# Two chained quantised and split matmuls: a prologue of three interleaved row tiles, stores and late loads on GpSimd's queue

**Profile.** How to read it: one execution, slowest core, us unless ns; L and a number is a source line. 1 busy time by engine, 2 the same in 40 slices (tenths; PEclk the granted TensorE clock), 3 DMA queues, 4 the chain that set the end, 5 groups by cost and what they waited for, 6 DMA issues and landing times.

```text
span 991.1 us, 12169 instructions
## 1 busy us (share of the span) xinstructions
PE 941.7 (95%) x5256; PEld 505.6 (51%) x5280; DVE 411.8 (42%) x829; ACT 229.4 (23%) x192; POOL 2.3 (0%) x16
## 2 busy tenths in 40 slices
PE   1799999988999899999999999999999999999997
PEld 1344444433455555555555555555555555555554
DVE  6674676675676632241413224141322414132201
ACT  6666578574733000000000000000000000000000
POOL 0000000000000000000000000000000000000000
PEclk9999999999999999999999999999999999999999
DMA  9958997765744322223322222332222231121211
GB/s 367 421 232 294 419 370 277 247 219 211 303 168 133 128 43 85 43 85 88 79 89 44 85 43 85 88 79 89 43 85 43 86 85 38 48 43 43 43 43 43
DMA packets 76441, 135.25 MB, mean 136 GB/s; under 512 B 61824, under 2 KB 61824, under 8 KB 61824
## 3 DMA queue, kind: packets, MB, share of 16 engines
q1 hardware_dynamic: 74080, 117.64, 35.4%
q10 hardware_dynamic: 2304, 16.78, 4.1%
HBM read 90.36 MB, written 29.37 MB: 121 GB/s over the span
## 4 chain that ended last, share of the span: by engine, by line
PE 80%; DMA 8%; DVE 5%; ACT 4%; issue 2%; SPq 1%; ACTq 0%; DVEq 0%
PE bank L946 64%; PE bank L901 13%; DMA stage<-in_w 2%; DVE arena L656 2%; ACT arena L401 2%; DMA rows<-in_x 2%; DMA arena<-in_ctx 2%; PE bank L953 2%; ACT arena L419 1%; DMA h_scratch<-rows 1%; DMA stage<-in_ctx 1%; DVE bn L566 1%; PE bank L879 1%; DMA stage<-in_b_t 1%; DMA normed<-in_w 1%
## 5 line engine op out<-in xcount | busy, mean ns | idle before, releaser
L946 PE MATMUL bank<-arena,rows_T 128*128 128x416 f16 (+1 forms) x3840 | 686.9, 339 | 1.5 <-issue 1.0
L946 PEld LDWEIGHTS bank<-arena,rows_T 128*128 128x128 f16 x3840 | 369.5, 97 | 304.7 <-issue 9.6
L901 PE MATMUL bank<-arena,rows_T 128*128 128x512 bf16 x1000 | 227.9, 386 | 14.7 <-issue 4.8
L901 PEld LDWEIGHTS bank<-arena,rows_T 128*128 128x128 bf16 x1024 | 100.3, 99 | 136.0 <-issue 14.5
L724 DVE SCALAR_TENSOR_TENSOR rows<-bank,derived,rows 128x416 f32<-128x416 f32 (+2 forms) x80 | 48.4, 641 | 253.3 <-PE bank L953 253.2
L440 ACT ACTIVATE z_stack_T<-bank 96x128 fp32r<-96x128 f32 x16 | 4.4, 273 | 564.7 <-PE bank L960 564.7
L566 DVE BATCH_NORM_STATS2 bn<-rows 128x6 f32<-128x512 f32 x124 | 76.5, 680 | 12.4 <-DMA rows<-in_x 10.2
L690 DVE SCALAR_TENSOR_TENSOR route<-bank,derived,scal 128x4 f32<-128x4 f32 x16 | 3.5, 222 | 115.9 <-PE bank L946 115.8
L626 DVE SCALAR_TENSOR_TENSOR rows<-bank,derived,rows 128x512 f32<-128x512 f32 x60 | 44.4, 747 | 12.7 <-PE bank L901 12.7
L401 ACT ACTIVATE arena<-arena,scal,derived 128x2048 int16<-128x2048 f32 x22 | 45.0, 2082 | 5.0 <-DMA arena<-in_ctx 5.0
L666 DVE SCALAR_TENSOR_TENSOR halves<-normed,ln,halves 128x2048 f16<-128x2048 f32 x14 | 32.9, 2351 | 29.0 <-ACT halves L434 29.0
(11 more groups left out here) (85 smaller groups left out, 241.1 us busy)
## 6 DMA issues: line engine op xcount, KB each, us to landing
arena<-in_ctx SPq DMA_DIRECT2D x22, 1024.0 KB, 16.6
stage<-in_w SPq DMA_DIRECT2D x17, 1042.0 KB, 6.1
out<-rows ACTq DMA_DIRECT2D x16, 1024.0 KB, 3.9
rows<-in_x SPq DMA_DIRECT2D x15, 1024.0 KB, 9.8
rows<-h_scratch SPq DMA_DIRECT2D x12, 1024.0 KB, 4.8
h_scratch<-rows SPq DMA_DIRECT2D x11, 1024.0 KB, 8.4
stage<-in_ctx SPq DMA_DIRECT2D x10, 1024.0 KB, 9.5
normed<-in_w SPq DMA_DIRECT2D x7, 1042.0 KB, 6.2
```

Of the source, the lines that this page charges most:

```text
L901: mm = mmul(bk, q1T[:, t % 4, kt, :], Q(b, n, kt), start=(kt == 0), stop=(kt == KT - 1 and not slow), skip_group_check=slow)
L946: mm = mmul(bank[c][:, 0:b - a], YT[:, s % 2, yh, kt, :], W(kt, wh, a, b), start=(first and kt == kts[0] and yh == 0 and wh == 0), stop=False,
```

**Old kernel.**

| what | value |
| --- | --- |
| time, median of 3 runs | 993.45 us (990.23 to 996.5) |
| profiled execution's own time | 992.92 us |
| its span in the trace | 991.1 us |
| PE busy | 941.7 us (95%) |
| DVE busy | 411.8 us (42%) |
| ACT busy | 229.4 us (23%) |
| mean granted TensorE clock | 0.996 |
| longest chain: PE / DMA / DVE / ACT | 80% / 8% / 5% / 4% |
| PE's largest waits, by what ended them | VectorE's clip (line 619) 24.8 us in 6; issue 4.8 in 1; transposes copied out (line 631) 4.6 in 3; a context tile's clip (line 636) 2.2 in 3 |
| one load of a row tile / of a context tile, issue to landing (median) | 9.8 / 16.6 us |
| rounding of one context tile on ScalarE (line 401) | 2.08 us |
| DMA engines' mean busy share, 75 to 100, 100 to 125, 125 to 150 us | 0.83, 1.01, 0.96 |
| one store of h / of out | 8.4 / 3.9 us |

**Computes.**

```python
def _layernorm(x, axis=-1, eps=1e-05):
    m = jnp.mean(x, axis=axis, keepdims=True)
    v = jnp.var(x, axis=axis, keepdims=True)
    return (x - m) / jnp.sqrt(v + eps)

# x: (2, 1024, 2048), ctx_4096: (2, 2048, 2048), f32
def fake_quant(x, s, z):
    q = jnp.clip(jnp.round(x / s + z), 0.0, 255.0)
    return (q - z) * s
def xattn(x1, x2, x1_scale, x1_zp, x2_scale, x2_zp):
    return jnp.matmul(fake_quant(x1, x1_scale, x1_zp), fake_quant(x2, x2_scale, x2_zp))
def ffn(x, W_up, gate_w, expert_bias, lora_A, lora_B):   # 4 experts, rank 8
    logits = x_flat @ gate_w.T + expert_bias
    one_hot = jax.nn.one_hot(jnp.argmax(logits, axis=-1), 4)
    base_out = jnp.einsum('bth,oh->bto', x, W_up)        # W_up: 2048 x 2048
    z = jnp.einsum('nh,erh->ner', x_flat, lora_A)
    d = jnp.einsum('ner,ehr->neh', z, lora_B)
    return base_out + jnp.einsum('neh,ne->nh', d, one_hot).reshape(B, T, H)
h = x + jnp.tanh(g_xattn[0]) * xattn(_layernorm(x), ctx_4096, ...)
out = h + jnp.tanh(g_ffn[0]) * ffn(_layernorm(h), ...)
```

**Modification.** The prologue takes three row tiles through the first two chunks of columns, interleaved a quarter chunk (one context tile) at a time; then the fourth tile follows with both, and the remaining two chunks are done for tiles 0 and 1 and then for tiles 2 and 3. The first row tile is loaded in four parts, on which its moments wait one by one. The first transposes move into the body of the branch on the zero point's remainder, and a few small steps of VectorE move behind the second moments. The stores of h, the loads of row tiles 6 to 15 and the first reload of h are issued by GpSimd's queue; SyncE's has the context and then W without them in between. The order of W's absolute sums and of its high and low parts is another, the parts of the last eight wait for one chunk of the last row tile each rather than for all, stage 2's first products wait for the banks one by one, and the last row tile is stored in two parts. The lists of VectorE and ScalarE are put in the corresponding order (those of the prologue are not shown).

```diff
-    order = [(t, n) for n in range(NCH) for t in range(HEAD)] + [
+
+    order = [(t, n) for n in range(2) for t in range(LEAD)] + [(LEAD, 0), (LEAD, 1)] + [
+        (t, n) for a in (0, 2) for n in range(2, NCH) for t in (a, a + 1)] + [
         (t, n) for t in range(HEAD, TILES) for n in range(NCH)]
     place = {tn: g for g, tn in enumerate(order)}
...
+        loads = [u for u in range(2 * TILES) if not TILES <= u < TILES + KEEP]
+        by_pool = [u for u in range(SPARE + 1, TILES)] + [TILES + KEEP]
+
+        def count(u, among):
+            return 16 * sum(1 for v in among if v <= u and slot(v) == slot(u))
...
+        def former(u):
+
+            return max(v for v in range(u) if slot(v) == slot(u) and not TILES - KEEP <= v < TILES)
...
             sp.dma_start(sc[:, :], scal).then_inc(s_scal, 16)
-            row(0)
+            for i in range(3):
+                sp.dma_start(Xc(0, i * 512, (i + 1) * 512), x_t[0, :, i * 512:(i + 1) * 512]).then_inc(s_x0[i], 16)
+            sp.dma_start(Xc(0, 1536, D), x_t[0, :, 1536:D]).then_inc(s_x[0], 16)
+            row(1)
             ctx_tile(0)
-            row(1)
-            for c in range(1, 4):
+            ctx_tile(1)
+            row(2)
+            for c in range(2, 6):
                 ctx_tile(c)
-            row(2)
             row(3)
-            for c in range(4, 8):
+            ctx_tile(6)
+            ctx_tile(7)
+            for c in range(8, 14):
                 ctx_tile(c)
             row(4)
-            for c in range(8, 10):
+            ctx_tile(14)
+            ctx_tile(15)
+            row(5)
+            for c in range(16, CT):
                 ctx_tile(c)
...
+            for i in range(KT + 8):
                 load_w(i)
             sp.wait_ge(s_lo, 15)
             sp.dma_start(Braw, b_t).then_inc(s_braw, 16)
...
+            def row(u):
+                pool.wait_ge(*stored(former(u)))
+                if u >= TILES:
+                    pool.wait_ge(*stored(u - TILES - KEEP))
+                    src = h_t[u - TILES - KEEP]
+                else:
+                    src = x_t[u]
+                nc.gpsimd.dma_start(Xt(u), src).then_inc(s_xg[slot(u)], 16)
+
+            def store(t):
+                pool.wait_ge(s_epi, place[(t, NCH - 1)] + 1)
+                nc.gpsimd.dma_start(h_t[t], Xt(t)).then_inc(s_hg[slot(t)], 16)
+
+            store(0)
+            store(1)
+            row(6)
+            row(7)
+            store(2)
+            store(3)
+            row(8)
+            row(9)
+            store(4)
+            store(5)
+            row(10)
+            store(6)
+            for t in range(7, TILES - KEEP):
+                store(t)
+                row(t + 4)
+            row(TILES + KEEP)
             pool.wait_ge(s_pm, 1)
             nc.gpsimd.partition_all_reduce(V["PM"], V["pm"], P, bass.bass_isa.ReduceOp.max).then_inc(s_PM, 1)
...
                 if n >= HALF:
-                    act.wait_ge(s_mm, NCH * TILES)
+                    act.wait_ge(s_mm, place[(TILES - 1, (n - HALF) // 2)] + 1)
...
+            def store_last(c0, c1):
+
+                s = TILES - 1
+                u = TILES + s
+                a, b = max(CUT[c0] - EXT, 0), CUT[c1] - EXT
+                act.wait_ge(s_e2, 5 * s + c1)
+                act.dma_start(o_t[rows_of(s), :, a:b], Xc(u, a, b)).then_inc(s_st[slot(u)], 16)
...
-            store2(TILES - 1)
-            for i in range(XB + 1):
-                act.wait_ge(s_st[i], max(stored(u)[1] for u in range(2 * TILES) if slot(u) == i))
+            store_last(0, 4)
+            store_last(4, 5)
...
-            period(8, lambda: abs_sum(0), lambda: abs_sum(1), lambda: w_high(0))
-            period(9, lambda: (abs_sum(2), w_high(1)), lambda: abs_sum(3), lambda: w_high(2))
-            period(10, lambda: abs_sum(4), lambda: w_high(3), lambda: (abs_sum(5), w_high(4)))
-            period(11, lambda: abs_sum(6), lambda: w_high(5), lambda: (abs_sum(7), w_high(6)))
-            period(12, lambda: abs_sum(8), lambda: w_high(7), lambda: (abs_sum(9), abs_sum(10)))
+            period(8, lambda: abs_sum(0), lambda: w_high(0), lambda: abs_sum(1))
+            for p in range(9, 12):
+                n = 2 * p - 17
+                period(p, lambda: (w_high(n), abs_sum(n + 1)), lambda: w_high(n + 1), lambda: abs_sum(n + 2))
...
+                    if u == 0 and i < 3:
+                        dve.wait_ge(s_x0[i], 16)
+                    elif i == 3 or u > 0:
+                        dve.wait_ge(*source)
...
+            dve.wait_ge(s_tanh, 2)
...
-            period(8, nothing, lambda: w_pow(0), lambda: w_pow(1))
-            period(9, lambda: (w_low(0), w_pow(2)), lambda: (w_low(1), w_pow(3)), nothing)
-            period(10, lambda: (w_low(2), w_pow(4)), lambda: (w_low(3), w_pow(5)), nothing)
-            period(11, lambda: (w_low(4), w_pow(6)), lambda: (w_low(5), w_pow(7)), nothing)
+            period(8, lambda: w_pow(0), nothing, lambda: (w_low(0), w_pow(1)))
+            for p in range(9, 12):
+                n = 2 * p - 17
+                period(p, lambda: w_low(n - 1) if n > 1 else None, lambda: (w_low(n), w_pow(n + 1)), lambda: w_pow(n + 2))
...
+            w_low(8)
...
-            def chunk(t, n, slow):
+            def part(t, n, k0, k1, slow):
+
                 g = place[(t, n)]
                 b = t // PER
                 bk = bank[ROT[g % 6]][:, :]
-                if g >= 6:
+                if k0 == 0 and g >= 6:
                     pe.wait_ge(s_epi, g - 5)
-                half_out(t, 0)
-                half_out(t, 1)
-                for kt in range(KT):
-                    if t in (0, PER) and kt % KG == 0:
+                for kt in range(KG * k0, KG * k1):
+                    if kt % GROUP == 0 or kt == KG * k0:
+                        half_out(t, kt // GROUP)
+                    if (t < HEAD or t == PER) and kt % KG == 0:
                         pe.wait_ge(s_q2, (b * NCH + n) * KG + kt // KG + 1)
                     mm = mmul(bk, q1T[:, t % 4, kt, :], Q(b, n, kt), start=(kt == 0),
-                              stop=(kt == KT - 1 and not slow), skip_group_check=slow)
-                if slow:
-                    if g == 0:
-                        pe.wait_ge(s_d1, 1)
-                    mm = column_term(bk, b, n)
-                mm.then_inc(s_mm, 1)
+                              stop=(kt == KT - 1 and not slow), skip_group_check=True)
+                if k1 == KG:
+                    if slow:
+                        if g == 0:
+                            pe.wait_ge(s_d1, 1)
+                        mm = column_term(bk, b, n)
+                    mm.then_inc(s_mm, 1)
+
+            def chunk(t, n, slow):
+                part(t, n, 0, KG, slow)
 
             def stage1(slow):
-                for n in range(NCH):
-                    for t in range(HEAD):
-                        chunk(t, n, slow)
-                        if n == 0 and t < HEAD - 1:
-                            transposes(t + 1)
-                        if n == NCH - 1 and t == 0:
-                            transposes(HEAD)
+                pe.wait_ge(s_idb, 1)
+                transposes(0)
+                part(0, 0, 0, 1, slow)
+                part(0, 0, 1, 2, slow)
+                transposes(1)
+                part(1, 0, 0, 2, slow)
+                part(0, 0, 2, 3, slow)
+                part(1, 0, 2, 3, slow)
+                transposes(2)
+                part(2, 0, 0, 3, slow)
+                for t in range(LEAD):
+                    part(t, 0, 3, 4, slow)
+                for k in range(3):
+                    for t in range(LEAD):
+                        part(t, 1, k, k + 1, slow)
+                transposes(LEAD)
+                for t in range(LEAD):
+                    part(t, 1, 3, 4, slow)
+                chunk(LEAD, 0, slow)
+                chunk(LEAD, 1, slow)
+                for a in (0, 2):
+                    for n in range(2, NCH):
+                        for t in (a, a + 1):
+                            chunk(t, n, slow)
+                    if a == 0:
+                        transposes(HEAD)
...
             flag1 = pe.alloc_register("delta1_bits")
             pe.wait_ge(s_dv, 7)
             pe.reg_load(flag1, V["dl1"][0:1, :].bitcast(I32))
-            pe.wait_ge(s_idb, 1)
-            transposes(0)
             with pe.If_ne(flag1, 0):
                 stage1(True)
             with pe.Else():
...
 
             LATE = 11
             pe.wait_ge(s_ye, 4)
-            pe.wait_ge(s_epi, NCH * TILES)
             for kt in range(LATE):
                 pe.wait_ge(s_lo, kt + 1)
                 for c in range(5):
+                    if kt == 0 and c < NCH:
+                        pe.wait_ge(s_epi, NCH * (TILES - 1) + c + 1)
                     products(0, c, [kt], kt == 0)
             pe.wait_ge(s_lo, KT)
             for c in range(5):
...
                     y_transposes(1, 0)
                     y_transposes(1, 1)
                 if c == 3:
```

(139 more changed lines are left out.)

**Forecast.** TensorE was taken to bound the kernel, 941.7 us of a 991.1 us span. Prologue 9, middle 6, start of stage 2 1 and end 1.5 make 17.5 us, less 1 for contention: 977 us, range 970 to 987.

**Effect.** Faster: a run takes 2.6% less time than it did.

The changed kernel takes 967.88 us (966.68 to 968.41, 4 runs), against 993.85 us of the kernel before beside it (990.23 to 996.5, 4 runs). The ratio is 0.9739, 95% interval 0.9707 to 0.9772: 26 us less.

What follows compares the result with a forecast made beforehand.

Steps and rivals of the forecast that it cites:

- The prologue: Start of stage 1, to row tile 4's transposes: earlier first transposes, context tiles worked as ready, split first load win 9 us.
- The middle: Later stage 1: row loads' own queue and W's other order win 6 of 7.9 us of waits for VectorE's clip.
- contention: Two queues sharing DMA engines, 83% and more busy from 75 to 150 us: 1 us taken off the gain.
- the wait at issue behind the branch: Prologue, after the first transposes: about 4.8 us, to be won by putting the branch ahead, where TensorE idles anyway.
- The way into stage 2: Start of stage 2: finer waits and the earlier transpose of z win 1 us.
- The end: Last store: issuing most of it earlier and leaving a fifth wins 1.5 us.
- its rival: Stage 1: slow GpSimd transfers, about eight row tiles late by 2 to 3 us, W pushed back: 1004 us; slower, chance 0.06.

**Why the prediction was off, and what made the kernel faster.**

The main cause of the 26 us is that TensorE stopped waiting in two stretches of stage 1, which carried 21 of the 24.8 us that the span lost: 9.0 up to row tile 8, won by the new prologue, and 12.0 from there to stage 2, won by the second queue and the new order of W's work together. With the prologue alone put back the changed kernel took 978.74 us (10.9 more); with the stores and late row loads back in SyncE's queue and the old order of W's sums and parts it took 980.92 (13.0 more); the remaining 2.0 are the shorter tail. These come to 25.9, but they are not exact parts: the 1.8 at the entry of stage 2 is in none of them, and the old prologue beside GpSimd's queue lost 2.8 us more between row tiles 5 and 8 than the kernel before does and got 1.9 back at the entry of stage 2. The two stretches are apart from each other: with both of the other edits put back row tile 8 still came at 133.09 us (133.15 in the changed kernel), and with the prologue put back the second stretch still took 131.1.

**The middle was the step that failed.** The forecast said that three waits for VectorE's clip, 2.75, 1.84 and 3.29 us, are what the stretch has to give, that they come from row loads behind W's loads in one queue, and that a queue of their own and W's other order would win 6 of the 7.9. The one queue was rightly named, but the order in it was the other way round: a load of W stood behind a row load that waited for a store. The kernel before shows it at the first of the three waits (SyncE's queue, then ScalarE's absolute sum of W, then VectorE's low part of W and its clip):

```profile
174.69 0.43 SPq L233 DMA_DIRECT2D h_scratch<-rows  x1
183.62 0.33 SPq L229 DMA_DIRECT2D rows<-in_x  x1
183.99 7.44 SPq L257 DMA_DIRECT2D stage<-in_w  x2
```

```profile
191.43 1.94 ACT L410 ACTIVATE arena<-stage 128x2084 f32<-128x2084 f32 x1 [6.34 <-DMA stage<-in_w]
```

```profile
200.14 2.39 DVE L656 SCALAR_TENSOR_TENSOR arena<-normed,wscale,arena 128x2084 f16<-128x2084 f32 x1 [3.42 <-ACT arena L419]
...
203.09 0.74 DVE L619 TENSOR_SCALAR halves<-halves,derived 128x2048 bf16<-128x2048 int16 x1
```

The buffer of the load of W was free at 179.72 us, and the load went at 183.99. ScalarE waited 6.34 us for it before the absolute sum; the high part behind that sum came late, VectorE's low part waited 3.42 us for the high part, and the clip for which TensorE waited stood behind the low part. From 165 to 258 us neither ScalarE nor VectorE waited for a row load. And the term was mis-sized twice. The stretch had more to give: the four row tiles from 186.27 to 257.24 us took 70.97 us before, against 4 x 14.70 us in the kernel after, so 12.2 us were lost there, and 7.9 of them show as waits for the clip; 1.9 more were a wait for a bank, and most of the rest was the clock (48 matmuls, one of which the trace misses, took 11.97 us after the wait of 3.29, where they take 10.5 at full clock; the granted clock was 0.88 there). And all of it went, not three quarters: the kernel after has no wait of TensorE in these four row tiles. Between the forecast's 6 and the measured 12.0 lie 6 of the 9.1 us by which it missed; 0.8 at the entry of stage 2, 0.5 at the end and the 1 us charged for contention make 8.3, and the rest is between the medians and the two profiled executions.

**Which of the two edits won the middle has no single answer.** With the stores and late row loads put back into SyncE's queue, W's new order kept, the kernel lost 5.7 us; with W's old order put back, the two queues kept, 0.8; with both, 13.0. Either edit acts on the same ring of waits, the one shown above. With two queues the load of W was no longer held; with the new order the lists had slack enough for a late one, except at row tile 14, where TensorE waited for ScalarE's copy of the transposes behind two late sums. So the queue is the stronger of the two, worth 12.2 us beside the old order (980.92 against 968.70) and 5.7 beside the new. The move also changed the order of the row loads and stores among themselves (a load now follows the store of an earlier tile, which has landed), and no run tells this from the second queue as such.

The Trainium skill, "PSUM — Partial Sum Buffer", section "Engine vs sequencer instructions", says that the queues of ScalarE and VectorE are strictly first in, first out. The trace agrees for VectorE: in the kernel before, ScalarE had rounded row tile 12 by 198.18 us, but VectorE's clip of it starts at 203.09, behind the low part of W that began at 200.14 after its wait of 3.42 us.

**The prologue came out at its size partly by luck: 9 us forecast, 7.1 measured to row tile 5 and 9.0 to row tile 8.** The forecast counted up to row tile 4, so its own stretch gave less. Its parts were not as told either. It took 4.8 us for the wait at issue behind the branch as a gain by itself. Moved alone in the kernel before, the transposes won nothing (994.69 us against 993.76): the next limit, the clip of the third context tile behind row tile 2's moments, stood at the same place. In the new prologue, which works on each context tile as it comes, the same move is worth 3.8 us (971.72 against 967.88). And 1.9 of the 9.0 us, which the forecast did not count, come after tile 5, where the kernel before waited 1.55 us for two clips; the first store of h, which frees a slot for row tile 6, goes out at 70.22 us instead of 83.84.

**The small terms.** The way into stage 2 won 1.8 us (1 forecast, for finer waits and an earlier transpose of z, which no run took apart). The end won 2.0 (1.5 forecast): the last store has 209 instead of 1,024 KB, and the span ends 4.44 instead of 6.46 us after the start of the last matmul.

**Contention was there, but cost TensorE nothing.** The forecast took off 1 us for it, and its rival had GpSimd's transfers slow and the row tiles late. From 50 to 150 us the DMA engines are up to fully busy and TensorE does not stop:

```profile
75.00:100.00 25.00, 25.00 (x129) 11.87 (x128) 12.60 (x25) 15.71 (x11) 2.54 (x5) 1.00 1.00 396
100.00:125.00 25.00, 25.00 (x142) 12.30 (x140) 17.01 (x38) 18.23 (x14) 2.57 (x5) 1.00 1.01 411
```

The slow transfers came true, the late row tiles didn't. The six stores issued from 70 to 117 us took 7.6 to 17.3 us from issue to landing on GpSimd's queue; with the stores and late row loads back in SyncE's queue and the new prologue kept, the same six took 3.9 to 9.0. TensorE did not wait for it: the new prologue issues the first two stores some 15 us earlier than the old one beside GpSimd's queue. With the old prologue put back the rival's way showed: the slow store of row tile 0 held the load of row tile 6 until 96.20 us, against 88.63 in the kernel before; VectorE waited 10.74 us for that load (6.49 before), and 2.8 us more than there were lost between row tiles 5 and 8. The medians over the whole kernel, 7.4 us for a store (8.4 before) and 9.4 for a row load (9.8), hide this.

**What to carry to other kernels.**

In one in-order queue a transfer that waits for a semaphore holds all behind it, also those whose own buffers are free (4.3 us for a load of W here). Sum up, for each stage, the time of the steady step against the time of the slowed steps, since the waits that a view names are less than what a stretch has lost. Two edits that break the same ring of waits don't add: undo them one by one and both together before naming one the cause (0.8, 5.7 and 13.0 us here). A wait at the head of a chain is worth its length only if nothing else ends at the same time, and that depends on the order of the rest.

**What was not expected of the hardware.**

A wait of TensorE of some 3 us cost up to twice its length. With the stores and late row loads put back into SyncE's queue, 16 matmuls after a wait of 3.30 us took 6.44 us instead of 3.62, at a granted clock of 0.55 for the stretch, the lower level of 1.2 GHz for most of it. It isn't so after each such wait: in the kernel before 63 matmuls (and one that the trace misses) behind a wait of 2.75 us took 13.98 us, at a granted clock of 1.00.

Stores on GpSimd's queue were slower than on SyncE's while the context was still arriving, and not after. The first six took 7.6 to 17.3 us from issue to landing, against 3.9 to 9.0 on SyncE's queue with the same prologue; the last six, from 130 us on, took 4.9 to 7.4 us, against 4.8 to 9.9. The issues took 0.53 to 0.86 us each, against mostly 0.33 to 0.43, a few up to 1.1, on SyncE's queue before. The Trainium skill, "SBUF — State Buffer", section "SBUF: two separate sides", warns that a DMA issued from GpSimd is held up while VectorE runs an operation that takes the port they share. The slower stores would fit that, but the cause stays open. From 75 to 125 us VectorE was 50 to 68% busy, and the DMA engines were full with either queue (mean busy share 0.96 to 1.01); from 130 to 210 us VectorE was busier (74%), the DMA engines less so (0.70), and the stores were fast, which speaks for the full DMA engines. But VectorE's operations differ between the two stretches, and no run takes VectorE's work away and leaves the transfers.
